# Attention block on eight cores: value bias through the output weights, middle parts on ScalarE, maxima rows placed by one transfer each

## The chip, the cores and the metric

One Trainium2 chip, eight cores, each working on its own 1024 tokens; the cores do not talk to each other. The metric is device time in microseconds (us) of the slowest core. A core has TensorE (PE in the profile; its weight loads are PEld), VectorE (DVE), ScalarE (ACT), GpSimd (POOL) and SyncE (SP), which only issues transfers here. ScalarE can issue transfers too.

## The reference

One sequence per core, `x` of 1024 x 256, 16 heads of width 16:

```python
x1 = layernorm(x) * g1 + b1
Q = x1 @ q_U @ q_V + q_b          # per head; K and V alike, with k_b and v_b
attn = softmax(causal(Q K^T / 4)) # 16 heads, 1024 x 1024
ctx = attn @ V
h = x + ctx @ out_U @ out_V + out_b
x2 = layernorm(h) * g2 + b2
h = h + gelu(x2 @ fc1_U @ fc1_V + fc1_b) @ fc2_U @ fc2_V + fc2_b
z = layernorm(x + h)
y = float8(z) @ float8(kernel) + bias     # products in f32, y in bf16
out = layernorm(z + y)
```

Since a row of `attn` sums to one, `attn @ (V + v_b)` is `attn @ V + v_b`, and `v_b` goes through the output weights as a constant row, `v_b @ out_U @ out_V`.

## The kernel before

The 1024 tokens are eight tiles of 128. Layer norm 1 and the projections run over two halves of 512 (`hf` 0 and 1). Attention runs over four chunks of queries, `CHUNKS` = 512, 256, 128 and 128 tokens, and in each over four groups of four heads, so there are sixteen blocks `b` = 0 to 15 (blocks 0 to 3 are the 512 first queries). The rest (output projection, MLP, quantized product, norms) runs by chunk, and its steps are laid between those of later blocks.

**Queries and keys.** They are kept as three bf16 parts that add up to the f32 value. For each of 8 results (`hf`, feature half `f`, `w` = query or key) PE computes the product (`qk`, L936), ScalarE writes the high part from the bank (`qk.hi`, L794), VectorE the remainder in f32 (L1154) and the middle part by a cast (L1157), and GpSimd the low part (L723). SyncE writes the three parts to a scratch in memory (`place`, L652) and fetches them back by six transfers for a half and a group of heads (`fetch`, L662) into `slots`, where each head has 112 rows: 16 spare rows (`PAD`) and 96 rows of parts.

**Row maxima.** For a block, PE computes all scores once (`max`, L961), VectorE takes row maxima (`max.out`, L1178 and L1181), GpSimd splits their negatives into three bf16 parts (`max_parts`, L754 to L761), PE turns these to 12 rows (three parts of four heads; `max_rows`, L900), ScalarE copies the rows to `m_rows` (L801), and SyncE puts the three rows of each head into the first spare query rows of that head by four transfers (`max_place`, L672). The spare key rows hold ones, so the second product of the scores (`scores`, L982; the causal mask added at L985) comes out with the maximum subtracted. PE waits for the block's placement at its first `scores`. Then ScalarE takes the exponential (`exp`, L813) and PE multiplies by the values (`values`, L1000).

**Queues.** Each engine runs its instructions in the order that `schedule()` writes at build time: a list scheduler over steps with a duration and a rank; the ranks are the table of numbers at the top of the file. It also puts idle matmuls of zeros (`warm`, L884) where it foresees a gap on PE. A transfer takes its place in the queue of the engine that issues it, and what stands behind it there waits until its own condition and its issue are over.

**Values.** `v` (L947) is computed two tiles at a time; VectorE adds `v_b` while it copies the bank to `vs` (L1162). GpSimd adds the output bias to `x` (`add_biases`, L731) before the output projection (L1018) is added to it (L1207).

**The end.** After the last `values`, chunk 3's own chain is left: output projection, norm 2 (its power on GpSimd, L714), MLP, norm 3, the split of chunk 1 to 3 into float8 steps (`quant`, L1223 to L1236 on VectorE; `quant_p`, L621 to L627, on GpSimd for chunks 0 to 2), the last product and norm 4.

## Time and profile before

| | us |
|---|---|
| median of 3 runs | 262.5 (261.61 to 262.89) |
| the profiled execution | 262.43 |
| its slowest core (5), first to last instruction | 260.6 |
| its other cores | 256.2 to 260.4 (core 4: 260.3) |
| PE busy / VectorE / ScalarE / GpSimd | 237.0 / 179.5 / 138.0 / 81.0 |

Durations below are of core 5 unless another is named. 1.8 us of the profiled time lie outside the span. A row of the time line gives a start, a duration, the engine, the line, the output and input by name, and in brackets how long the engine sat idle before and what ended that. A clock of 1.00 is TensorE at 2.4 GHz, 0.50 is 1.2 GHz. Two records of the trace are one f32 matmul.

### The profile page before, as it was taken

Reading aid. Unit: us, or ns where it says so; the run is one execution under the profiler, and the core shown is the slowest. Engines: PE = TensorE matmul, PEld = TensorE weight load, DVE = VectorE, ACT = ScalarE, POOL = GpSimd, SP = SyncE. Lnnn points to the kernel's source line nnn. Section 1 sums busy time; section 2 is a strip of 40 time slices with the busy share of each in tenths; the row PEclk is TensorE's granted clock in tenths of the full one; section 3 lists DMA queues with packets and bytes.
Section 4 is the critical chain, followed back from the end, with each engine's and each line's share of the span. In section 5 each row is a group of like instructions: output and inputs, shape, how many; then the busy total and the mean of one; then the engine's idle time right before and its main releaser. Section 6 shows DMA issues by size and latency. Waiting matters only on the chain.

```text
span 260.6 us, 6634 instructions; the slowest of 8 cores (256.2 to 260.6 us)
## 1 busy us (share of the span) xinstructions
PE 237.0 (91%) x2354; PEld 150.6 (58%) x2354; DVE 179.5 (69%) x555; ACT 138.0 (53%) x299; POOL 81.0 (31%) x148
## 2 busy tenths in 40 slices
PE   7999959979992999999998999999999989998970
PEld 7854734644441444565543455467777667887960
DVE  6628957998763387979437999996787710375893
ACT  0153222207671667738765065867878878782420
POOL 8855301588401000113100212188203010226321
PEclk9999988999997699999999999999999999999996
DMA  6997599937396000000000000000000200000011
GB/s 146 259 199 236 142 165 221 239 90 203 100 186 207 3 3 3 0 3 0 2 3 1 0 4 2 3 0 3 3 4 4 81 3 3 3 4 1 0 43 42
DMA packets 8145, 17.02 MB, mean 65 GB/s; under 512 B 1584, under 2 KB 5136, under 8 KB 7888
## 3 DMA queue, kind: packets, MB, share of 16 engines
q1 hardware_dynamic: 7968, 16.59, 26.1%
q8 instruction: 19, 0.31, 0.5%
q14 instruction: 14, 0.11, 0.2%
q10 hardware_dynamic: 144, 0.01, 0.0%
HBM read 12.30 MB, written 4.19 MB: 63 GB/s over the span
## 4 chain that ended last, share of the span: by engine, by line
PE 59%; DVE 12%; SPq 10%; issue 7%; DMA 6%; POOL 3%; ACT 2%; POOLq 0%; DVEq 0%; ACTq 0%
PE bank L982 10%; PE bank L961 9%; PE bank L1000 9%; SPq L662 7%; PE bank L900 5%; PE bank L936 5%; PE bank L884 5%; PE bank L1044 4%; PE bank L1050 4%; PE bank L1018 4%; SPq L672 3%; DMA slots<-scratch 2%; DMA slots<-m_rows 2%; DVE st L1123 2%; DMA scratch<-early_p 2%
## 5 line engine op out<-in xcount | busy, mean ns | idle before, releaser
L813 ACT ACTIVATE probs<-bank 128x512 f32<-128x512 f32 (+3 forms) x172 | 83.5, 527 | 41.2 <-PE bank L985 25.9
L1181 DVE CUSTOM_DVE_ANT_0 trash<-bank,mask 128x128 bf16<-128x128 f32 (+3 forms) x128 | 58.8, 485 | 20.7 <-PE bank L961 20.2
L982 PE MATMUL bank<-slots 112*128 112x128 bf16 (+3 forms) x400 | 57.5, 247 | 7.3 <-DMA slots<-m_rows 5.8
L961 PE MATMUL bank<-slots 112*128 112x512 bf16 (+1 forms) x192 | 50.9, 331 | 4.6 <-DMA slots<-scratch 3.1
L982 PEld LDWEIGHTS bank<-slots 112*128 112x128 bf16 x400 | 31.2, 98 | 34.3 <-ACT probs L813 18.4
L1178 DVE TENSOR_REDUCE mx<-bank 128x1 f32<-128x512 f32 x64 | 44.0, 687 | 9.9 <-PE bank L961 9.5
L1000 PE MATMUL bank<-probs,vs 128*17 128x128 f32 (+3 forms) x800 | 39.8, 322 | 0.0
L754 POOL TENSOR_SCALAR m_part<-mx 128x4 bf16<-128x4 f32 (+2 forms) x16 | 3.9, 244 | 96.3 <-DVE mx L1189 80.1
L961 PEld LDWEIGHTS bank<-slots 112*128 112x128 bf16 x192 | 17.2, 98 | 23.5 <-issue 9.0
L884 PE MATMUL bank<-warm_zero 128*128 128x128 bf16 x366 | 26.6, 232 | 1.6 <-DVE bank L1077 1.6
L884 PEld LDWEIGHTS bank<-warm_zero 128*128 128x128 bf16 x366 | 24.3, 105 | 3.4 <-DVE bank L1077 1.6
L985 PE MATMUL bank<-mask_t,ident_b 128*128 128x128 bf16 x128 | 23.8, 223 | 0.0
L1000 PEld LDWEIGHTS bank<-probs,vs 128*17 128x17 f32 x800 | 18.3, 97 | 9.2 <-issue 3.9
L723 POOL TENSOR_TENSOR early_p<-qk_rest,early_p 128x512 bf16<-128x512 f32 x8 | 9.4, 1170 | 24.7 <-DVE early_p L1157 24.7
L1050 PE MATMUL bank<-early_u,fc_w 128*128 128x128 f32 (+2 forms) x64 | 16.7, 386 | 0.1
L1044 PE MATMUL bank<-early_p,fc_w 128*128 128x128 f32 (+2 forms) x64 | 16.4, 389 | 0.2 <-ACT early_p L838 0.2
L714 POOL TENSOR_TENSOR rstd<-var_eps,half_neg 128x1 f32<-128x1 f32 (+2 forms) x14 | 11.0, 788 | 16.9 <-DVE var_eps L1135 16.5
L1197 DVE RECIPROCAL rden<-bank 128x4 f32<-128x4 f32 (+2 forms) x16 | 3.3, 204 | 18.3 <-PE bank L900 18.2
L848 ACT ACTIVATE early_u<-bank,cols 128x128 f32<-128x128 f32 (+2 forms) x32 | 13.4, 482 | 4.3 <-PE bank L1044 4.3
L794 ACT ACTIVATE early_p<-bank,cols 128x512 bf16<-128x512 f32 x8 | 5.5, 687 | 17.7 <-PE bank L936 17.7
L985 PEld LDWEIGHTS bank<-mask_t,ident_b 128*128 128x128 bf16 x128 | 12.7, 99 | 1.7 <-issue 0.9
L741 POOL TENSOR_TENSOR x<-x,early_x 128x256 f32<-128x256 f32 (+2 forms) x4 | 5.1, 1282 | 22.1 <-DVE early_x L1207 22.1
(115 smaller groups left out, 323.7 us busy)
## 6 DMA issues: line engine op xcount, KB each, us to landing
scratch<-early_p SPq DMA_DIRECT2D x8, 384.0 KB, 5.2
slots<-scratch SPq DMA_DIRECT2D x16, 192.0 KB, 4.1
slots<-scratch SPq DMA_DIRECT2D x16, 128.0 KB, 4.3
fc_w<-fc SPq DMA_DIRECT2D x1, 1280.0 KB, 7.7
x<-hidden SPq DMA_DIRECT2D x2, 512.0 KB, 11.7
slots<-scratch SPq DMA_DIRECT2D x16, 64.0 KB, 4.3
early_u<-q_fold SPq DMA_DIRECT2D x2, 432.0 KB, 10.6
early_u<-k_fold SPq DMA_DIRECT2D x2, 432.0 KB, 12.1
```

Source lines behind the costliest of these rows:

```text
L662: sp.dma_start(slots[p0:p0 + 2 * DH * n:2, w, hf, g * HG:(g + 1) * HG, :].rearrange("p h s -> p (h s)"), src.rearrange("n h s -> n (h s)") ...
L813: act.activation(p[:, u * at_once:(u + 1) * at_once, lo:w], ps[:, :, lo:w], ACT.Exp, scale=SCALE).then_inc(exp_done, 1)
L848: act.activation(hid(c)[:, f, :], psum("fc1_v", c, f)[:, 0:w], ACT.Gelu_apprx_tanh, bias=fc1b[:, f:f + 1]).then_inc(gelu_ok, 1)
L884: pe.matmul(bank[PO][:, 0:P], warm_zero[:, :], warm_zero[:, :], start=True, stop=True)
L961: pe.matmul(dst[:, 0:k1 - k0], queries(slice(0, KM), g * HG + hh, i * P, P), keys(slice(0, KM), g * HG + hh, k0, k1 - k0), start=True, sto ...
L982: last = pe.matmul(dst[:, k * w + lo:(k + 1) * w], keys(slice(0, KM), h, j * P, P), queries(slice(0, KM), h, q0 + lo, w - lo), start=True, ...
L985: last = pe.matmul(dst[:, k * w + lo:k * w + lo + P], ident_b[:, :], mask_t[:, :], start=False, stop=True)
L1000: last = pe.matmul(bank[po][32 * hh:32 * hh + DH + 1, lo:w], vs[:, jj, g * HG + hh, :], p[:, hh, lo:w], start=(jj == 0), stop=(jj == key_s ...
L1044: pe.matmul(dst[:, 0:w], w1v[:, f * P:(f + 1) * P], u_mem[:, place_of(c)], start=True, stop=True).then_inc(hid_pe, 1)
L1050: last = pe.matmul(dst[:, 0:CHUNKS[c][1]], w2u[:, f, :], hid(c)[:, f, :], start=(f == 0), stop=(f == F - 1))
L1178: dve.tensor_reduce(dst, a[:, :], AX.X, ALU.max).then_inc(row_max, 1)
L1181: dve.tensor_tensor_reduce(trash[:, k % TRASH, 0:w], a[:, 0:w], mask[:, HALF - w:HALF], 1.0, 3.0 * NEG, ALU.add, ALU.max, dst).then_inc(ro ...
```

## The change

1. **Value bias.** VectorE no longer adds `v_b`; ScalarE copies the bank (`v.out`). GpSimd spreads `v_b` to `vb_wide`, PE multiplies it by the folded output weights (`bias_o`, two f32 matmuls of 256 columns), VectorE adds the result to the output bias row. `add_biases` waits for that. The row transfer is shorter by 256 columns.
2. **Middle parts.** The cast of the remainder moves from VectorE to ScalarE (`qk.mid`), behind a new hand-over; GpSimd and `place` wait for it.
3. **Maxima rows.** All 12 rows go to each of the block's four heads, in one transfer of 12 rows x 4 heads. Which rows count is now in the spare key rows: a pattern `head_of` with ones in the three rows of each head. GpSimd builds it at the start (a fill and two selects of 16 x 2048), ScalarE copies it to the four groups of the first half at the start, GpSimd to those of the second half behind the first `max_parts` (`late_rows`). Two of GpSimd's three fills of 16 x 4096 f32 go; the third moves to where the last one was.
4. **Queues.** The placements of blocks 0 to 3 are issued by ScalarE, right behind its copy of the rows; those of blocks 4 to 15 stay with SyncE. The load of the MLP weights (`fc_w`) waits for the copy of block 3's rows.
5. **Order.** The rank table is another, so `schedule()` writes another order; steps move between others on every engine, the amount of work does not change but for 1 to 4 and the fillers.

```diff
-                step("qk.rest", a, "dve", 1230, rank, ...)
-                step("qk.lo", a, "pool", 1200, rank, [("qk.rest", a)])
+                step("qk.rest", a, "dve", 620, rank, ...)
+                step("qk.mid", a, "act", 520, rank, [("qk.rest", a)])
+                step("qk.lo", a, "pool", 1200, rank, [("qk.mid", a)])
...
-            step("v.out", (pr,), "dve", 660, RANK_V[hf], [("v", (pr,)), "row"])
+            step("v.out", (pr,), "act", 560, RANK_V[hf], [("v", (pr,))])
...
-        step("max_place", (b,), "sp", 2750, early - RANK_CHAIN, [("max_rows.out", (b,))])
+        step("max_place", (b,), "sp" if b >= G else "act", 640, early - RANK_CHAIN, [("max_rows.out", (b,))])
...
-                for hh in range(HG):
-                    sp.dma_start(queries(slice(0, MROWS), g * HG + hh, q0, w), m_rows[MROWS * hh:MROWS * (hh + 1), b % 2, 0:w]).then_inc(m_placed[b], 16)
+                dst = slots[0:MROWS * HG, 0, q0 // HALF, g * HG:(g + 1) * HG, q0 % HALF:q0 % HALF + w]
+                sp.dma_start(dst, m_rows[:, b % 2:b % 2 + 1, 0:w].broadcast_to([MROWS * HG, HG, w])).then_inc(m_placed[b], 16)
+
+            def load_fc():
+                sp.wait_ge(mt_sb, G)
+                sp.dma_start(fc_w[:, :], fc).then_inc(loaded["fc"], 16)
...
-            pool.memset(slots[0:PAD, 1, 0, :, :].bitcast(F32), ONES).then_inc(rows_ok, 1)
-            pool.memset(slots[0:PAD, 0, 1, :, :].bitcast(F32), 0.0).then_inc(rows_ok, 1)
+            pool.memset(head_of[:, :, :].bitcast(F32), ONES).then_inc(head_ok, 1)
+            pool.wait_ge(head_ok, 1)
+            pool.affine_select(out=head_of[:, :, :], in_=head_of[:, :, :], compare_op=ALU.is_ge, fill=0.0,
+                               base=0, pattern=[[-MROWS, HG], [0, HALF]], channel_multiplier=1).then_inc(head_ok, 1)
...
+            def late_rows(g):
+                pool.tensor_copy(head_rows(1, g), head_of[:, :, :].rearrange("p h s -> p (h s)").bitcast(F32)).then_inc(heads_placed[1], 1)
...
+            act.wait_ge(head_ok, 3)
+            for g in range(G):
+                act.activation(head_rows(0, g), head_of[:, :, :].rearrange("p h s -> p (h s)").bitcast(F32), ACT.Copy).then_inc(heads_placed[0], 1)
...
+            def qk_middle(hf, f, w):
+                k = th("qk.rest", hf, f, w)
+                need(act, qk_r, k)
+                act.activation(part_of(f, w, 1), qk_rest[:, (k - 1) % 2, :], ACT.Copy).then_inc(qk_mid, 1)
...
+            def max_place(b):
+                if b >= G:
+                    return
...
+                act.wait_ge(mt_sb, th("max_rows", b))
+                dst = slots[0:MROWS * HG, 0, q0 // HALF, g * HG:(g + 1) * HG, q0 % HALF:q0 % HALF + w]
+                act.dma_start(dst, m_rows[:, b % 2:b % 2 + 1, 0:w].broadcast_to([MROWS * HG, HG, w])).then_inc(m_placed[b], 16)
...
+            def bias_o():
...
+                for c in range(C):
+                    last = pe.matmul(dst[:, 0:D], vb_wide[:, c, :], wo[:, c, :], start=(c == 0), stop=(c == C - 1))
+                last.then_inc(bo_pe, 1)
```

**SyncE's queue from the parts of the second half on.** `scratch<-early_p` is a `place`, `slots<-scratch` with 48, 32 and 16 rows a `fetch`, `slots<-m_rows` a `max_place`. Before:

```order
L652 DMA scratch<-early_p 128x3x512 x4
L672 DMA slots<-m_rows 3x512 x4
L662 DMA slots<-scratch 48x2048 x2
L662 DMA slots<-scratch 32x2048 x2
L662 DMA slots<-scratch 16x2048 x2
...
L672 DMA slots<-m_rows 3x512 x4
...
L665 DMA fc_w<-fc 128x2560
L672 DMA slots<-m_rows 3x512 x8
L672 DMA slots<-m_rows 3x256 x16
```

And of the changed kernel:

```order
L668 DMA scratch<-early_p 128x3x512 x4
L678 DMA slots<-scratch 48x2048 x2
L678 DMA slots<-scratch 32x2048 x2
L678 DMA slots<-scratch 16x2048 x2
...
L692 DMA fc_w<-fc 128x2560
L688 DMA slots<-m_rows 12x4x256 x4
L688 DMA slots<-m_rows 12x4x128 x8
```

No placement stands between or behind the 24 fetch transfers of the second half any more.

**ScalarE at the first blocks.** `vs` is the copy of the values, `m_rows` the copy of the maxima rows, `probs` an exponential. Before:

```order
L794 ACTIVATE early_p<-bank,cols 128x512 x4
L801 ACTIVATE m_rows<-bank 12x512
L813 ACTIVATE probs<-bank 128x512 x4
L813 ACTIVATE probs<-bank 128x384 x4
L801 ACTIVATE m_rows<-bank 12x512
L813 ACTIVATE probs<-bank 128x256 x4
```

And of the changed kernel:

```order
L821 ACTIVATE vs<-bank 128x32x16 x2
L847 ACTIVATE m_rows<-bank 12x512
L856 DMA slots<-m_rows 12x4x512
L868 ACTIVATE probs<-bank 128x512 x4
L868 ACTIVATE probs<-bank 128x384 x4
L868 ACTIVATE probs<-bank 128x256
L847 ACTIVATE m_rows<-bank 12x512
L856 DMA slots<-m_rows 12x4x512
```

The transfer stands behind each copy and ahead of the exponentials that follow.

**TensorE between the value products and the first `max`.** `wv,early_x` is `v`, `wo,vb_wide` is `bias_o`, `ident,early_x` turns the normed second half, `warm_zero` are fillers. Before:

```order
L900 MATMUL bank<-ident,o_sb 128x128 x4
L884 MATMUL bank<-warm_zero 128x128 x16
L947 MATMUL bank<-wv,early_x 128x256 x8
L900 MATMUL bank<-ident,early_x 128x128 x8
L961 MATMUL bank<-slots 128x128
```

And of the changed kernel:

```order
L1011 MATMUL bank<-wv,early_x 128x256 x8
L987 MATMUL bank<-wo,vb_wide 128x256 x2
L939 MATMUL bank<-warm_zero 128x128 x5
L955 MATMUL bank<-ident,early_x 128x128 x8
L939 MATMUL bank<-warm_zero 128x128 x22
L1027 MATMUL bank<-slots 128x128
```

The product of the bias and 27 fillers now stand between `v` and the first `max`, the 16 fillers ahead of `v` are gone.

## Rows read from the trace of the kernel before

**Rows 1.** The page: TensorE's granted clock in 40 slices.

```profile
PEclk9999988999997699999999999999999999999996
```

**Rows 2.** Stretches, core 5: length, busy time of PE, PEld, DVE, ACT, POOL, clock, DMA.

```profile
90.00:229.00 139.00, 136.04 (x1506) 83.58 (x1498) 97.39 (x292) 95.08 (x200) 29.23 (x71) 1.00 0.02 6
...
88.00:89.00 1.00, 1.00 (x9) 0.55 (x8) 0.25 (x2) 0.85 (x3) 0.00 (x0) 0.57 0.00 0
```

**Rows 3.** TensorE's time line: blocks' first scores (L982), turned maxima rows (L900), core 5.

```profile
58.55 0.38 PE L982 MATMUL bank<-slots 112*128 112x512 bf16 x1 [0.89 <-DMA slots<-m_rows]
...
63.81 0.39 PE L900 MATMUL bank<-ident_b,m_part 128*12 128x128 bf16 x4
...
69.58 0.38 PE L982 MATMUL bank<-slots 112*128 112x512 bf16 x1 [0.29 <-DMA slots<-m_rows]
...
84.27 0.59 PE L982 MATMUL bank<-slots 112*128 112x512 bf16 x1 [4.64 <-DMA slots<-m_rows]
...
88.09 0.59 PE L900 MATMUL bank<-ident_b,m_part 128*12 128x128 bf16 x4
...
95.73 0.38 PE L982 MATMUL bank<-slots 112*128 112x512 bf16 x1
```

**Rows 4.** ScalarE's time line, the copies of maxima rows, core 5.

```profile
53.82 0.59 ACT L801 ACTIVATE m_rows<-bank 12x512 bf16<-12x512 bf16 x1 [4.64 <-PE bank L900]
...
72.20 0.57 ACT L801 ACTIVATE m_rows<-bank 12x512 bf16<-12x512 bf16 x1
```

**Rows 5.** SyncE's time line, core 5.

```profile
54.43 2.93 SPq L672 DMA_DIRECT2D slots<-m_rows  x4
...
68.43 7.72 SPq L662 DMA_DIRECT2D slots<-scratch  x12
76.19 0.57 SPq L665 DMA_DIRECT2D fc_w<-fc  x1
76.81 23.82 SPq L672 DMA_DIRECT2D slots<-m_rows  x10
```

**Rows 6.** The chain that ended last, core 5: start, us, what.

```profile
79.11 5.02 DMA slots<-m_rows
```

**Rows 7.** Time line of the start, GpSimd, ScalarE and VectorE, core 5.

```profile
1.72 0.29 POOL L692 TENSOR_SCALAR_AFFINE_SELECT ident_b<-ident_b 128x128 bf16<-128x128 bf16 x1
1.96 3.50 POOL L694 MEMSET slots<- 16x4096 f32 x1
...
13.86 0.78 ACT L786 ACTIVATE early_x<-bank,cols 128x512 f32<-128x512 f32 x1 [3.97 <-PE bank L900]
...
22.28 0.43 DVE L1157 CAST early_p<-qk_rest 128x512 bf16<-128x512 f32 x1
...
22.50 0.69 ACT L794 ACTIVATE early_p<-bank,cols 128x512 bf16<-128x512 f32 x1 [1.03 <-PE bank L936]
...
22.79 1.16 POOL L723 TENSOR_TENSOR early_p<-qk_rest,early_p 128x512 bf16<-128x512 f32 x1 [1.11 <-DVE early_p L1157]
```

**Rows 8.** Who waited for whom: us in total, times, longest.

```profile
PEld bank L982 <- ACT probs L813: 18.4, 47, 1.2
```

**Rows 9.** TensorE's first `max`, core 5, then core 3.

```profile
37.00 0.49 PE L961 MATMUL bank<-slots 112*128 112x128 bf16 x3 [3.05 <-DMA slots<-scratch]
...
36.35 0.49 PE L961 MATMUL bank<-slots 112*128 112x128 bf16 x3 [2.11 <-DMA slots<-scratch]
```

**Rows 10.** Stretches: core 5 from 40, then core 3 from 38; columns as before.

```profile
40.00:41.00 1.00, 1.00 (x3) 0.33 (x2) 0.00 (x0) 0.00 (x0) 0.00 (x0) 0.50 0.94 275
...
38.00:39.00 1.00, 1.00 (x3) 0.29 (x2) 1.00 (x3) 0.00 (x0) 0.00 (x0) 1.00 1.00 131
```

**Rows 11.** Time line of the end, GpSimd and VectorE, core 5.

```profile
236.67 0.74 POOL L714 TENSOR_TENSOR rstd<-var_eps,half_neg 128x1 f32<-128x1 f32 x1
...
235.88 0.15 DVE L1135 TENSOR_SCALAR var_eps<-mv 128x1 f32<-128x1 f32 x1
```

**Rows 12.** The page's transfers: queue, count, size, us from issue to landing.

```profile
fc_w<-fc SPq DMA_DIRECT2D x1, 1280.0 KB, 7.7
```

120 lines of the change are left out of this document (74 added, 46 removed).

## The prediction

> **What bounds the kernel now.** The page comes first: by the table above TensorE is busy for 237.0 of 260.6 us, but the row of the granted clock has two dents, at the sixth and seventh slice and from the twelfth on, where it was idle and then slow [rows 1]. So I looked for the waits of TensorE with the time line and found where they stand. From 90 to 229 us it is busy for 136.04 of 139 us [rows 2]: there only less TensorE work or fewer gaps could help, and at most 3 us. The one large wait is at the first scores of block 2: 4.64 us, ended by the placement of the maxima rows [rows 3]. SyncE's time line tells why. ScalarE had those rows ready at 72.77 [rows 4], but the four transfers stood behind twelve fetch transfers (68.43 to 76.15) and the load of the MLP weights; they were issued from 76.81 on [rows 5] and landed 5.02 us after the last of them was out [rows 6]. For 11.4 us finished rows lay in a queue. All eight cores show this wait. After it TensorE works at 1.2 GHz: clock 0.57 still in the stretch from 88 to 89, so full speed is back near 88.9 [rows 2], and a 112x512 matmul takes 0.59 instead of 0.38 us [rows 3].
>
> **The change part by part**, as a sum on the profiled execution of 262.43 us (span 260.6; the median of the runs is 262.5, so the same to 0.1 us). Every term is a step of core 5.
>
> Block 2's wait. In the new order its placement is issued by ScalarE about 0.1 us behind its copy. Scores of block 2 are reached some 9.7 us after those of block 1 (69.58 to 79.3 [rows 3]), and the copy is over at 72.77; one issue costs 0.64 us (SyncE's rows: 2.93 us for four, 0.73 with its gap [rows 5]). Even with the worst landing of the trace, 5.02 us, the rows are there at 78.6, before TensorE asks. The wait goes: -4.64. So does the slow stretch behind it, 84.27 to 88.9, half lost: -2.15 (bounds -1.9 and -2.3).
>
> Block 0's placement. Four issues of 2.93 us in all become one [rows 5], worth at most 2.3 us, and VectorE is freed of four casts of 0.43 [rows 7] and of two value copies in this stretch. But thirteen `max` of block 1 stand ahead of the first scores in TensorE's queue, and VectorE paces them, so not all of it is had: -1.5 (0 to -2.3).
>
> Block 1's placement gets tighter. TensorE now has about 4.0 us of work between the turning of its rows (63.81 [rows 3]) and its first scores, for before it had 5.8 us (to 69.58) and the new order asks for block 1 ahead of the last `values` of block 0. The chain needs 0.39 for the turning, 0.59 for the copy [rows 3, 4], 0.64 for the issue, 0.2 for hand-overs, so 1.8 us plus the landing. Landing from issue lay at 1.8 us for blocks 0 and 1 (last issue near 56.7, TensorE released at 58.55; 67.7 and 69.58 [rows 3, 5]) and at 5.0 for block 2 behind the MLP weights. The fetches are in full flow now, so I take 3.0: +0.8 (0 to +2.8).
>
> ScalarE's four issues. Each holds it for 0.64 us and lets nothing of the exponentials pass meanwhile. Block 0's falls where ScalarE idled for 4.64 us [rows 4]; the other three are 2.2 us with the hand-over, and TensorE waits for exponentials in short pieces all along (18.4 us in 47 waits [rows 8]). It has `max` work between, so half of it: +1.0 (0 to +2.2).
>
> The start. The middle part is 0.69 us on ScalarE (its copies of that size) for 0.43 on VectorE, plus one more hand-over [rows 7]; both writes that the first fetch waits for go this way: +0.3. The fill and two selects of the head pattern, and ScalarE's four copies of 16x1024, come ahead of ScalarE's first real work at 13.86 [rows 7]. A fill of 4096 columns took 3.50, so one of 1024 is 0.9. A select of 128 columns took 0.29: taken wholly by column it would be 4.6 us for 2048, at the rate of a fill 1.75 us plus its fixed part; I take 1.9 us each, nearer to the fill, since rows of 128 columns are mostly fixed cost. Then the pattern is ready at 2.0 + 0.9 + 3.8 = 6.7, and four copies of some 1.0 us are over at 10.8: hidden by TensorE's own start. Its cover is 3.0 us; beyond it each us is lost (bound +2.4).
>
> The first `max`. On core 5 TensorE idled 3.05 us before it and then ran at half clock from 37.8 to 41 (0.50); core 3 idled 2.11 us and stayed at 1.00 [rows 9, 10]. The new order has the bias product (0.86 us, two f32 matmuls of 256 columns) and 27 fillers there, for 16 fewer ahead of `v`: idle falls to about 1.8 us, nearest to core 3. That is worth 3.3 us at half clock, 1.65, on core 5, but core 4 never had the slow stretch and is as long (260.3), so for the slowest core: -0.5 (0 to -1.65). The 0.86 us themselves lie in the idle time; without it they would cost 0.86.
>
> At no cost: the value copies and the other casts on ScalarE (it idles for most of 37 to 53), the wide copy of `v_b` and GpSimd's moved fill (done long before the first low part), the shorter row transfer, the late load of the MLP weights (needed only near 125), the single transfer for blocks 4 to 15 (none of them is waited for).
>
> The middle, 90 to 229. Another order of the same work. TensorE has 2.96 us of gaps: 0 (-1.5 to +1.5).
>
> The end. On GpSimd norm 2's power for chunk 3 ran at 236.67, 0.64 us after its input was ready (0.15 from 235.88), behind two steps of chunk 1's split and the residual add [rows 11]. In the new order chunk 1's MLP result is asked of TensorE some 2 us nearer the start relative to the last `values`, so the split is done sooner, and the residual add stands behind the power: -0.8 (0 to -1.5).
>
> The sum: -4.64 - 2.15 - 1.5 + 0.8 + 1.0 + 0.3 - 0.5 - 0.8 = -7.5. 262.4 - 7.5 = **254.9 us**. All bounds to the good give about 249, which asks for every one at once; the middle case lies between 251 and 258.
>
> **The rivals.**
>
> *The second queue brings little because the engines that move the data are the same.* For it speaks that the transfer share is high while fetches run, and that a placement took 5.0 us behind other traffic [rows 6]; against it that the 5.0 us were spent behind 1.3 MB in its own queue. Then every placement of blocks 0 to 3 lands 5.0 us after its issue: block 0 gains 0 instead of 1.5, block 1 waits 2.8 instead of 0.8, and block 2 still does not wait. 254.9 + 1.5 + 2.0 = 258.4, and with one more slow stretch behind block 1's wait 260. The Trainium skill has a rule of this kind ("DMA: Bandwidth & Descriptors", Issuing engines are not separate DMA queues): transfers started from several engines run on the same 16 DMA engines, and issuing them in parallel saves only the sequencer's time, usually small beside the transfer. By that rule this case would be the likely one; here the trace shows the sequencer's share as the larger, 4.0 us of waiting and 2.3 us of issuing against 5.0 of landing [rows 5, 6].
>
> *The wait moves to block 3.* The MLP weights (1.3 MB, 7.7 us to landing [rows 12]) now start at the moment at which block 3's rows are copied. TensorE has 7.1 us from the end of that turning (88.6) to block 3's first scores (95.73) [rows 3]; chain and landing need 1.4 + 5.0, so it is just in time; at a landing of 7.7 it waits 2.0 us and loses 1 to 2 us of clock: 258 to 259.
>
> *GpSimd becomes the bound; slower than before.* One mechanism: its wide operations on 16 rows go at the rate of a two-input row, 1.16 us for 512 columns or 2.3 ns a column [rows 7], or worse. Two selects are then 9.4 us and more, the pattern is ready at 12.3, ScalarE's copies end at 16.4 instead of 13.86: +2.5. And the four `late_rows` copies of 1024 columns are 9.4 us instead of about 4.4, ahead of block 1's `max_parts`, so TensorE waits some 4.5 us at the turning of block 1's rows and loses 2.2 of clock. 254.9 + 2.5 + 4.5 + 2.2 = 264.1, slower. It decides from 1.7 ns a column on; at a fill's 0.85 ns [rows 7] there is none of it. The trace has no wide one-input copy on GpSimd, hence a chance. The Trainium skill ("GPSIMD Engine Reference", Engine selection) puts one-input work there at roughly line rate and two-input work at half; by that rule this rival would not come.
>
> *The new order costs in the middle or at the end* what it saves in front: a gap of 3 us more in the stretch that is now 98% busy, and no gain at the end: 259 and up to 262.
>
> **How the numbers follow.** Forecast 0.68; same engines 0.12; block 3 0.06; GpSimd 0.06; order 0.08. The likeliest is the forecast, 254.9. A range of 8 in 10 takes the forecast's own span from 250.8 and the second and third case up to 260.2. What this kernel's measurement can tell from no change is about 0.5%, 1.3 us. Faster by more than that: the first three cases and half of the last, 0.68 + 0.12 + 0.06 + 0.03 = 0.89, and I give 0.88. Within it: 0.06. Slower: 0.06.
>
> **What would show it.** Right: no wait of TensorE over 1 us for `slots<-m_rows` in blocks 1 to 3, one dent of the clock row fewer, block 0's first scores 1 to 2 us sooner, span near 253. Each step wrong: a wait at block 1's first scores (landing), at block 3's (weights), at the turning of block 1's rows with GpSimd as releaser (`late_rows`), ScalarE's first activation of `early_x` later than 14 us (the pattern), more than 4 us of TensorE gaps in the middle. The prediction as a whole would be wrong if blocks 0 to 3 are paced by ScalarE once its queue carries the issues, so that the wait is gone and the time with it is not.

## The result, and the profile of the changed kernel

The change makes the kernel slower, by 1.3 to 2.5%, where I had forecast it faster. Some executions, such as the one of 279.79 us here and eight of the ten of e3 below (the other two took 261.64 and 262.30), have four cores that run longer at a lower granted clock, and are no measure of a kernel.

| | before | changed |
|---|---|---|
| median, us | 262.06 (261.21 to 262.89) | 266.70 (265.71 to 279.79) |
| ratio, 95% interval | 1 | 1.0189 (1.0132 to 1.0246) |
| profiled execution, us | 262.43 | 265.71 |
| its slowest core, span, us | core 5, 260.6 | core 7, 264.0 |
| spans of the cores, us | 256.2 to 260.6 | 258.0 to 264.0 |

The forecast of 254.9 us missed by 11.8, and the range ended at 260.2. The largest gain that I had counted came: block 2's wait is gone. Other waits stand in its place. The page's clock row of the changed kernel has its dents from the ninth slice on, and three where [rows 1] has two:

```profile
PEclk9999999977979988999999999999999999999997
```

TensorE's time line, core 7, has the blocks' first scores (now L1048) and the turned maxima rows (L955), as [rows 3] of before:

```profile
56.97 0.59 PE L1048 MATMUL bank<-slots 112*128 112x512 bf16 x1 [3.30 <-DMA slots<-m_rows]
...
64.42 0.39 PE L955 MATMUL bank<-ident_b,m_part 128*12 128x128 bf16 x4
...
72.47 0.38 PE L1048 MATMUL bank<-slots 112*128 112x512 bf16 x1 [3.46 <-DMA slots<-m_rows]
...
84.45 0.39 PE L1048 MATMUL bank<-slots 112*128 112x512 bf16 x1
...
88.41 0.39 PE L955 MATMUL bank<-ident_b,m_part 128*12 128x128 bf16 x4
...
97.03 0.42 PE L1048 MATMUL bank<-slots 112*128 112x512 bf16 x1 [2.55 <-DMA slots<-m_rows]
```

Block 2 (84.45) doesn't wait. Blocks 0, 1 and 3 do, 9.31 us together, against 5.82 in [rows 3]. The other cores are of the same kind: 2.4 to 3.9 us at block 0, 1.2 to 3.6 at block 1, 0.8 to 2.6 at block 3. Behind each wait of core 7 the clock falls to 1.2 GHz for a while. The stretches of core 7 (length, busy time of the engines, clock, DMA share, GB/s):

```profile
57.00:63.00 6.00, 6.00 (x25) 2.53 (x29) 2.87 (x13) 3.73 (x7) 2.24 (x8) 0.50 0.84 206
72.00:77.00 5.00, 4.53 (x28) 2.59 (x29) 2.38 (x11) 2.88 (x5) 1.81 (x7) 0.66 0.02 5
97.00:101.00 4.00, 3.97 (x23) 1.93 (x24) 1.50 (x7) 2.65 (x5) 1.05 (x5) 0.57 0.00 0
```

Taken as lost clock that is 6 x 0.50 + 5 x 0.34 + 4 x 0.43 = 6.4 us. ScalarE, as [rows 4] of before, does what I had forecast of it. It issues each transfer behind its copy (L847), 0.60 us after the copy's start:

```profile
51.59 1.29 ACTq L856 DMA_DIRECT2D slots<-m_rows  x1
64.95 0.57 ACT L847 ACTIVATE m_rows<-bank 12x512 bf16<-12x512 bf16 x1
65.55 0.82 ACTq L856 DMA_DIRECT2D slots<-m_rows  x1
...
89.50 0.79 ACTq L856 DMA_DIRECT2D slots<-m_rows  x1
```

But SyncE ([rows 5] of before) is now held by nothing: all 24 fetches of the second half go out in one row, and the MLP weights in the same moment as block 3's rows:

```profile
53.86 15.09 SPq L678 DMA_DIRECT2D slots<-scratch  x24
89.50 0.36 SPq L692 DMA_DIRECT2D fc_w<-fc  x1
```

The chain of waits (start, us, what), where [rows 6] had one piece:

```profile
51.59 5.24 DMA slots<-m_rows
...
65.55 6.78 DMA slots<-m_rows
...
89.50 7.39 DMA slots<-m_rows
```

The issue is prompt and the landing is late. I had taken 3.0 us of landing for block 1; it was 6.78.

The two traces are compared stage by stage. I cut the span at the starts of ScalarE's copies of the output of blocks 3, 11 and 15 (`out_copy`): 106.83, 197.31 and 229.16 before (core 5), 110.03, 199.59 and 233.82 now (core 7). TensorE's clock is full in the first two of the stretches behind them. The stretches (length, busy time of the engines, clock, DMA share, GB/s), before, then changed:

```profile
106.80:197.30 90.50, 88.55 (x904) 52.78 (x903) 71.70 (x207) 59.24 (x119) 23.86 (x53) 1.00 0.01 2
197.30:229.20 31.90, 30.90 (x454) 23.55 (x451) 12.81 (x43) 25.38 (x54) 4.32 (x13) 1.00 0.07 19
229.20:260.60 31.40, 22.07 (x252) 19.93 (x252) 21.41 (x62) 11.26 (x36) 11.20 (x14) 0.93 0.05 19
```

```profile
110.00:199.60 89.60, 86.25 (x885) 51.82 (x885) 69.49 (x196) 57.97 (x115) 22.64 (x53) 1.00 0.01 3
199.60:233.80 34.20, 32.87 (x471) 24.72 (x470) 16.99 (x56) 28.22 (x57) 5.04 (x14) 1.00 0.05 19
233.80:264.00 30.20, 21.94 (x248) 19.84 (x248) 18.87 (x57) 11.57 (x36) 10.44 (x13) 0.95 0.05 18
```

| stage | before | changed | difference |
|---|---|---|---|
| to block 3's copy | 106.83 | 110.03 | +3.20 |
| from block 3's to block 11's | 90.48 | 89.56 | -0.92 |
| from block 11's to block 15's | 31.85 | 34.23 | +2.38 |
| from there to the end | 31.44 | 30.18 | -1.26 |

In the first stretch TensorE is busy for 2.3 us less, in the second for 2.0 more: the MLP's last product of chunk 0 and the turnings of chunk 1 now stand behind block 11's last values instead of ahead of them. Its gaps grow by 1.4 and 0.3 us, and shrink by 1.1 at the end, where the work is the same. Together the three stages are +0.2 us. The loss is in the first row. (These are the slowest cores of two executions; over all eight cores block 3's copy starts at 102.7 to 106.9 before and at 102.6 to 110.0 now.)

### The profile page after: what moved, and what is told of

Its sections match the earlier page's. It is cut to its first block, busy times and chain, and to the rows that moved or that the text cites. A ratio compares the mean times of both kernels' runs of the same rounds, so it can differ in the third digit from the quotient of the medians.

```text
span 264.0 us, 6595 instructions; the slowest of 8 cores (258.0 to 264.0 us)
## 1 busy us (share of the span) xinstructions
PE 238.2 (90%) x2347; PEld 151.1 (57%) x2347; DVE 174.6 (66%) x544; ACT 150.8 (57%) x315; POOL 82.4 (31%) x155
## 4 chain that ended last, share of the span: by engine, by line
PE 64%; DVE 10%; DMA 10%; issue 8%; ACT 3%; POOL 3%; ACTq 0%; POOLq 0%; DVEq 0%
PE bank L1048 12%; PE bank L1027 11%; PE bank L1066 10%; DMA slots<-m_rows 7%; PE bank L1000 5%; PE bank L955 5%; PE bank L1110 4%; PE bank L1084 4%; PE bank L1116 3%; DMA x<-hidden 3%; PE bank L1011 3%; PE bank L1051 2%; DVE st L1189 2%; ACT probs L868 2%; POOL rstd L742 1%
## 5 line engine op out<-in xcount | busy, mean ns | idle before, releaser
L1048 PE MATMUL bank<-slots 112*128 112x128 bf16 (+3 forms) x400 | 59.9, 251 | 10.2 <-DMA slots<-m_rows 9.3
L1027 PE MATMUL bank<-slots 112*128 112x512 bf16 (+1 forms) x192 | 52.7, 340 | 2.8 <-DVE mx L1241 1.4
L1048 PEld LDWEIGHTS bank<-slots 112*128 112x128 bf16 x400 | 32.3, 98 | 36.1 <-ACT probs L868 14.8
L1241 DVE TENSOR_REDUCE mx<-bank 128x1 f32<-128x512 f32 x64 | 43.9, 686 | 11.4 <-PE bank L1027 9.6
L1066 PE MATMUL bank<-probs,vs 128*17 128x128 f32 (+3 forms) x800 | 40.4, 325 | 0.5 <-ACT probs L868 0.5
L1027 PEld LDWEIGHTS bank<-slots 112*128 112x128 bf16 x192 | 17.8, 101 | 22.4 <-issue 5.0
L939 PE MATMUL bank<-warm_zero 128*128 128x128 bf16 x355 | 24.6, 228 | 1.6 <-DVE bank L1143 1.6
L1051 PE MATMUL bank<-mask_t,ident_b 128*128 128x128 bf16 x128 | 24.7, 230 | 0.0
L939 PEld LDWEIGHTS bank<-warm_zero 128*128 128x128 bf16 x355 | 22.7, 103 | 3.1 <-DVE bank L1143 1.6
L742 POOL TENSOR_TENSOR rstd<-var_eps,half_neg 128x1 f32<-128x1 f32 (+2 forms) x14 | 10.8, 774 | 26.8 <-DVE var_eps L1201 26.4
L1116 PE MATMUL bank<-early_u,fc_w 128*128 128x128 f32 (+2 forms) x64 | 16.1, 387 | 0.0
L1110 PEld LDWEIGHTS bank<-early_p,fc_w 128*128 128x128 f32 x64 | 8.9, 190 | 4.8 <-ACT early_u L903 3.5
L1116 PEld LDWEIGHTS bank<-early_u,fc_w 128*128 128x128 f32 x64 | 9.4, 191 | 3.5 <-issue 3.4
## 6 DMA issues: line engine op xcount, KB each, us to landing
early_u<-k_fold SPq DMA_DIRECT2D x2, 432.0 KB, 11.8
```

What stands on the lines that cost most here:

```text
L742: pool.tensor_tensor(rstd[n][:, group], var_eps[n][:, group], half_neg[:, group], ALU.pow).then_inc(ln[n]["rstd"], 1)
L939: pe.matmul(bank[PO][:, 0:P], warm_zero[:, :], warm_zero[:, :], start=True, stop=True)
L1027: pe.matmul(dst[:, 0:k1 - k0], queries(slice(0, KM), g * HG + hh, i * P, P), keys(slice(0, KM), g * HG + hh, k0, k1 - k0), start=True, sto ...
L1048: last = pe.matmul(dst[:, k * w + lo:(k + 1) * w], keys(slice(0, KM), h, j * P, P), queries(slice(0, KM), h, q0 + lo, w - lo), start=True, ...
L1051: last = pe.matmul(dst[:, k * w + lo:k * w + lo + P], ident_b[:, :], mask_t[:, :], start=False, stop=True)
L1066: last = pe.matmul(bank[po][32 * hh:32 * hh + DH + 1, lo:w], vs[:, jj, g * HG + hh, :], p[:, hh, lo:w], start=(jj == 0), stop=(jj == key_s ...
```

## The experiments

Two theories stood at first. **A**: a placement's landing depends on what else the core's transfers do at that time, and the new order asks for the rows earlier. **B**: ScalarE's new work (issues, casts, value copies) delays blocks 0 to 3. The wait on TensorE is read from its time line each time. "Fourth copy" is block 3's `out_copy`. The changed kernel is the base unless said otherwise.

**e1, old order.** Before's table of ranks in the changed kernel:

```diff
-RANK_FIRST = -1909.062
+RANK_FIRST = -569.415
...
```

> The changed kernel with the rank table of the kernel before; everything else of the change stays. Theory A (the landing of the placements is what costs, 4.4 to 7.4 us on ScalarE's queue beside other transfers, and the new order asks for them too early and costs 2.4 us between blocks 11 and 15): with the old order block 1's scores stand behind the last values of block 0, so the waits for placements shrink, and the late stretch goes back to 31.9 us: 258 to 261. Theory B (ScalarE's new work, the casts, copies and issues, is what costs): as slow as the changed kernel, 265 to 267.

261.27 us, ratio 0.9993 (0.9964 to 1.0022). Block 0 waits 2.0 to 3.5 us, block 1 at most 1.0, no later one. Fourth copy at 102.4 to 104.3. All of ScalarE's new work is in this kernel, so B alone isn't the loss. The stretch from block 3's copy to block 11's is 92.3, 1.8 over before: with the changed step durations the same ranks give another order.

**e2, new order alone.** The kernel before with the changed table.

```diff
-RANK_FIRST = -569.415
+RANK_FIRST = -1909.062
...
```

> The kernel before with the rank table of the changed one, nothing else. Theory A: block 2's wait for its placement behind the fetches stays or grows, and the late stretch is 2 us longer: 264 to 267. Theory B: the order is harmless, 261 to 263.

271.77 us, ratio 1.0396 (1.0351 to 1.0440), worse than expected. The wait is now at block 3, 4.2 to 6.4 us. On core 5 its rows were copied at 89.35 and stood behind twelve fetches and the weights until 95.34; SyncE's time line, then TensorE's:

```profile
86.75 7.77 SPq L662 DMA_DIRECT2D slots<-scratch  x12
94.56 0.74 SPq L665 DMA_DIRECT2D fc_w<-fc  x1
95.34 5.54 SPq L672 DMA_DIRECT2D slots<-m_rows  x8
```

```profile
101.88 0.58 PE L982 MATMUL bank<-slots 112*128 112x512 bf16 x1 [4.84 <-DMA slots<-m_rows]
```

So the new table is no gain in the old kernel: finished rows stand behind bulk transfers again, now those of block 3. It says less of the changed kernel's order, for with the old step durations the same table writes another one: on core 5 the second half's parts are written from 67.9 us on, against 45.6 on that core in the changed kernel.

**e3, fetches held.** The second half's fetches wait until block 0's (block 1's) rows have landed.

```diff
+                if hf == 1:
+                    sp.wait_ge(m_placed[f], 16)
```

> The changed kernel, but SyncE starts the first two groups' fetches of the second half only once block 0's placement has landed, and the last two once block 1's has. Theory A in its form 'the fetches delay the placements': block 1's placement lands in 2 to 3 us instead of 4.5 to 6.9, its wait of 1.2 to 3.6 us goes, block 0's shrinks in part (writes of the parts are still moving): 262 to 264.5. If the landing is long for its own sake (48 pieces from 12 rows): landings stay at 5 to 7 and the time at 266 to 268.

263.20 us, ratio 1.0083 (1.0043 to 1.0124), a time on which I build nothing. The waits are read on cores 4 to 7. Block 1's is gone on three of them; on the fourth it is 0.46 us, with 0.61 at block 2. Block 0's (0.8 to 2.1) and block 3's (0.8 to 2.6) stay. Fetches beside block 1's rows made these late.

**e4, MLP weights early.** They start right behind the last fetch.

```diff
             def load_fc():
-                sp.wait_ge(mt_sb, G)
                 sp.dma_start(fc_w[:, :], fc).then_inc(loaded["fc"], 16)
```

> The changed kernel with the load of the MLP weights right behind the last fetch, not waiting for block 3's rows. Block 3's placement (5.7 to 7.5 us to landing now) should land in 2 to 3 us, its wait of 2.5 us and the slow clock behind it go: 262.5 to 264.5 by theory A. If the landing is long for its own sake, no change: 266 to 267. Block 2's placement must not land later than its scores ask.

262.33 us, ratio 1.0036 (0.9999 to 1.0072). Block 3's wait is gone on all cores, block 0's (1.5 to 4.8) stays, and block 1's (1.6 to 3.4) on seven of the eight. So block 3's rows were late for the weights beside them.

**e5, both.**

> The changed kernel with both edits tried singly: the fetches of the second half are held until block 0's (then block 1's) maxima rows have landed, and the MLP weights start behind the last fetch instead of beside block 3's rows. Theory A (rows land late because other transfers of the core are in flight; each of blocks 0, 1 and 3 is late for that reason): no wait of TensorE for the maxima rows at blocks 1 to 3, 1 to 4 us left at block 0, fourth out_copy near 100 to 103 us on every core, blocks 11 to 15 still 34.2 and the tail 30.2, spans 254 to 257, time 256 to 259 us, that is 4 to 5 us under the kernel before. Theory C (the two repairs only move the wait to the next block): a wait of 2 us and more comes back at block 2 or 3 and the time stays at 261 to 263.

259.82 us, ratio 0.9907 (0.9859 to 0.9955). Blocks 1 and 3 don't wait; block 0 waits 0.7 to 4.8 us, and 0.2 to 1.2 come back at block 2 on four cores. Spans 249.4 to 257.9: the cores on which block 0 waits long are the long ones. A holds, C mostly not, but I had expected 256 to 259. On cores 2, 3, 6 and 7 block 0's rows landed 2.81 to 2.84 us after their issue on ScalarE's queue, since the fetches waited for them; ScalarE, then TensorE, core 7:

```profile
54.39 1.27 ACTq L857 DMA_DIRECT2D slots<-m_rows  x1
```

```profile
57.23 0.38 PE L1049 MATMUL bank<-slots 112*128 112x512 bf16 x1 [0.77 <-DMA slots<-m_rows]
```

So a landing from ScalarE's queue is not late by itself. On the other four cores it took 4.0 to 6.9 us.

**e6, an exchange on SyncE.** The kernel before; nothing is moved but block 2's placement, ahead of the fetch of the last four heads.

```diff
     ORDER, BANKS = schedule()
+    ORDER.remove(("max_place", (2,)))
+    ORDER.insert(ORDER.index(("fetch", (1, 3))), ("max_place", (2,)))
```

> The kernel before, with one exchange in SyncE's order: block 2's four placement transfers ahead of the fetch of the second half's last four heads (and so ahead of the MLP weights), nothing else changed, no second queue. If the 4.6 us at block 2 were time spent queued behind work on SyncE: issue at 72.8 to 75.7 instead of 76.8, landing 2 to 4 us later, wait of 0 to 1 us at block 2, no half clock behind it, oc3 near 98 to 101, time 255 to 258 us. If the transfers in flight decide (landing 5 us and more beside the first fetches): wait of 1.5 to 3 us, 258 to 260 us. If the queue had no share in it: 261 to 262 us.

256.56 us, ratio 0.9766 (0.9694 to 0.9838). SyncE's time line, core 1:

```profile
65.48 3.90 SPq L664 DMA_DIRECT2D slots<-scratch  x6
70.22 2.92 SPq L674 DMA_DIRECT2D slots<-m_rows  x4
73.19 3.62 SPq L664 DMA_DIRECT2D slots<-scratch  x6
76.85 0.57 SPq L667 DMA_DIRECT2D fc_w<-fc  x1
```

Block 2's rows go out at 70.22 instead of 76.81 [rows 5]; no core waits at blocks 1 to 3, and the fourth copy is at 96.0 to 99.5. My reading of what bounds the kernel was right, and two lines take nearly all of what I had promised of the whole change.

**e7, the second queue in the kernel before.** ScalarE issues the four transfers of each of blocks 0 to 3.

```diff
...
+            def max_place(b):
+                if b >= G:
+                    return
...
+                act.wait_ge(mt_sb, th("max_rows", b))
+                for hh in range(HG):
+                    act.dma_start(queries(slice(0, MROWS), g * HG + hh, q0, w), m_rows[MROWS * hh:MROWS * (hh + 1), b % 2, 0:w]).then_inc(m_placed[b], 16)
```

> The kernel before, with only the issues of the first four blocks moved: ScalarE issues each block's four placement transfers right behind its copy, in the old order of work, old 3-row transfers, old value bias and old casts. My prediction's view of the second queue: block 2's wait gone, landing 2 to 3 us from the last issue, 256 to 258 us. Theory A: landings of 4 to 7 us beside the fetches, so waits of 1 to 3 us at blocks 1 or 2 remain; with ScalarE held 2.6 us by four issues a block 258 to 261 us.

270.52 us, ratio 1.0310 (1.0236 to 1.0384): both theories had it wrong. Blocks 1 to 3 don't wait for their rows at all (block 0 does, 2.1 to 4.0 us). Instead ScalarE is away, and TensorE waits for exponentials; ScalarE's time line, then TensorE's, core 1:

```profile
78.48 2.87 ACTq L815 DMA_DIRECT2D slots<-m_rows  x4
```

```profile
82.00 0.34 PE L996 MATMUL bank<-slots 112*128 112x384 bf16 x1 [2.58 <-ACT probs L827]
```

From one block's output copy to the next it is 14.5 and 15.3 us instead of 10.3 and 11.3 (e6). An issue of ScalarE's isn't hidden there: on every core TensorE waits 2.8, 2.6 and 2.4 us for exponentials at blocks 1, 2 and 3, and half clock follows (0.57 from 84 to 88 on core 1).

**e8, the changed kernel, rows on SyncE's queue.** One transfer a block, in the changed order, all from SyncE; the fetches behind wait with it.

```diff
             def max_place(b):
-                if b < G:
-                    return
                 c, g = BLOCKS[b]
...
-                if b >= G:
+                if b >= 0:
                     return
```

> The changed kernel, with the one placement transfer of each of blocks 0 to 3 issued by SyncE at the same place of the order instead of by ScalarE. SyncE then waits for block 1's rows with the fetches of the last eight heads of the second half behind it, so these start later. Theory A (the traffic in flight sets the landing, not the queue): block 1's wait shrinks from 1.2 to 3.6 to 0 to 1.5 us, since half the fetches are held back; block 0's and block 3's stay; 261 to 264 us against 266.7. If a queue of its own is what gets the rows through: waits at blocks 0 to 3 longer than in the changed kernel, over 267 us.

258.16 us, ratio 0.9824 (0.9745 to 0.9904), 8.5 us under the changed kernel. No waits at blocks 1 to 3; block 0 waits 0.8 to 5.6. The MLP weights still start at block 3's rows, but behind them (83.19 for the rows, 84.06 for the weights, core 7), and block 3 doesn't wait. The second queue, which I had counted as the gain of this change, is its loss, together with what it lets loose; this run doesn't part the two.

**e9, all but the queue and the order.** e8 with before's table and the exchange of e6.

```diff
-RANK_FIRST = -1909.062
+RANK_FIRST = -569.415
...
+    ORDER.insert(ORDER.index(("fetch", (1, 3))), ("max_place", (2,)))
```

> The changed kernel in the old order of work (before's table) with the rows of every block placed by SyncE, block 2's ahead of the second half's last four heads: so value bias, middle casts, twelve rows and key pattern of the change on top of the kernel of the exchange (256.56 us). If those parts are as cheap as I forecast: block 0's chain shorter by 2.3 us of issuing but b0's landing longer, sum 255 to 258 us, block 0's wait 1 to 4 us, no wait at blocks 1 to 3. Theory D (the twelve-row transfer itself lands late, 5 us and more, since it moves 48 pieces at once instead of four times 3): block 0 waits 2 to 5 us with a half-clock stretch behind, fourth out_copy near 98 to 102, 258 to 261 us.

257.57 us, ratio 0.9873 (0.9823 to 0.9922). Block 0's wait is 0.6 to 0.8 us on all cores. SyncE and TensorE, core 1:

```profile
53.08 0.99 SPq L688 DMA_DIRECT2D slots<-m_rows  x1
```

```profile
55.95 0.38 PE L1048 MATMUL bank<-slots 112*128 112x512 bf16 x1 [0.75 <-DMA slots<-m_rows]
```

That is 2.87 us from issue to release, where four transfers took 4.12 (54.43 to 58.55, [rows 3, 5]), though they move 12 KB and the one moves 48. Theory D (the shape makes it late) falls.

**e10, four transfers of three rows,** else as e9.

```diff
+                for hh in range(HG):
+                    sp.dma_start(slots[MROWS * hh:MROWS * (hh + 1), 0, q0 // HALF, g * HG + hh, q0 % HALF:q0 % HALF + w], m_rows[MROWS * hh:MROWS * (hh + 1), b % 2, 0:w]).then_inc(m_placed[b], 16)
```

> The same, but each block's rows go in four transfers of three rows as in the kernel before (the key pattern stays; the other nine rows of a head keep their zeros). It leaves value bias, middle casts and key pattern of the change alone. Theory D: block 0's wait as in the exchange kernel, 0.9 to 2.0 us, and 1 to 3 us less time than the run with one transfer. Theory E (block 0's rows are late because of the writes to scratch still in flight, whatever the shape): waits of 1 to 5 us that differ from core to core as with one transfer, time within 1 us of that run. If value bias and casts cost nothing, 255 to 257 us; if they cost the start, the first scores come later than 54.5 to 58.2 us by that.

259.85 us, ratio 0.9946 (0.9894 to 0.9999), by the medians 2.3 us more than with one. Block 0 waits 1.9 to 3.3, and on seven of the eight cores its release is 4.1 to 4.2 us behind the first issue, against 2.83 to 2.87 in e9.

**e11, the same in the changed order.**

> The changed kernel with its own order, all rows placed by SyncE in four transfers of three rows each. Against the run with one transfer on SyncE (258.16 us, block 0 waits 0.8 to 5.6): theory D block 0 waits 1 to 3 us, 255 to 258 us; theory E no better, and with 2.9 us of issues instead of 0.9 ahead of the landing 258 to 261 us, with 0 to 1.5 us of waiting at block 1.

258.85 us, ratio 0.9902 (0.9865 to 0.9938), against 258.16 with one: no difference beyond the intervals. Block 0 waits 2.0 to 2.6, without the long waits of e8, and blocks 1 and 2 0.2 to 1.0.

**e12, only the exchange and the twelve rows** on the kernel before. Value bias, casts and order are its own; I put GpSimd's four pattern copies behind block 0's `max_parts`.

```diff
+    for g in range(G):
+        ORDER.insert(ORDER.index(("max_parts", (0,))) + 1, ("late_rows", (G - 1 - g,)))
...
+                sp.dma_start(dst, m_rows[:, b % 2:b % 2 + 1, 0:w].broadcast_to([MROWS * HG, HG, w])).then_inc(m_placed[b], 16)
```

> The kernel before in its own order, with SyncE's exchange (block 2's rows ahead of the fetch of the last four heads) and, of the change, only the twelve rows in one transfer with the key pattern copied by engines, on SyncE's queue; no second queue, old value bias and casts. In the run that had this transfer and SyncE's queue TensorE was released 2.85 us after the issue at block 0 on all eight cores, against 4.12 with four transfers. So against the exchange alone (256.56 us, ratio 0.9766) block 0 gains 1.2 us or less: 254.5 to 256.5 us, block 0's wait near 0.6, none at blocks 1 to 3, 90.5 and 31.85 us in the later blocks as before. If the fills and copies of the pattern cost the start (the two selects, ScalarE's four copies), the first scores come no sooner than 54.5 to 58.2 us and the time is 256.5 to 258.

259.04 us, ratio 0.9876 (0.9806 to 0.9946), 2.5 us worse than expected. GpSimd, then TensorE, core 6:

```profile
53.44 3.00 POOL L740 COPY slots<-head_of 16x1024 f32<-16x1024 f32 x3
```

```profile
65.69 0.59 PE L921 MATMUL bank<-ident_b,m_part 128*12 128x128 bf16 x4 [3.48 <-POOL m_part L778]
```

Six cores show this wait, 3.4 to 3.5 us. The copies (three of the four in this window) and ten bias additions behind them are ahead of block 1's `max_parts` here, where the changed kernel has the same copies and four additions: the mechanism of my third rival, by what stands in the queue and not by its rate.

**e13, the pattern copied later,** behind block 2's `max_parts`.

```diff
-        ORDER.insert(ORDER.index(("max_parts", (0,))) + 1, ("late_rows", (G - 1 - g,)))
+        ORDER.insert(ORDER.index(("max_parts", (2,))) + 1, ("late_rows", (G - 1 - g,)))
```

> The run before in its own order with the exchange and one twelve-row transfer (259.04 us), with one thing mended: there GpSimd's four pattern copies stood ahead of block 1's max_parts, so TensorE waited 3.5 us for them at 65.7; here they stand behind block 2's max_parts, where GpSimd idled. If that is all that cost it: no wait of TensorE for m_part over 1 us, block 0's wait near 0.6 us, 254.5 to 256.5 us, 1 us or so under the exchange alone. If the single transfer brings nothing: the same as the exchange alone, or over.

256.12 us, ratio 0.9788 (0.9761 to 0.9815). The wait for `m_part` is gone. Four cores don't wait at block 0 at all, the others 0.5 to 2.8 us. SyncE on core 3, then on core 4, and core 4's TensorE:

```profile
45.71 6.19 SPq L661 DMA_DIRECT2D scratch<-early_p  x4
54.22 0.99 SPq L681 DMA_DIRECT2D slots<-m_rows  x1
...
46.17 3.10 SPq L661 DMA_DIRECT2D scratch<-early_p  x4
51.60 0.99 SPq L681 DMA_DIRECT2D slots<-m_rows  x1
```

```profile
57.62 0.58 PE L1005 MATMUL bank<-slots 112*128 112x512 bf16 x1 [2.79 <-DMA slots<-m_rows]
```

Both cores issue the rows 2.3 us after the last write's issue. Where the four writes of 384 KB went out over 6.2 us, TensorE didn't have to wait; where they went out within 3.1, it was released 6.0 us after the issue. In this run the cores with 3.1 to 4.0 us (0, 1, 4) landed after 4.8 to 6.0. It isn't a rule without exception: in e9 core 2 wrote within 2.75 us and was released in 2.85, but there the rows were issued 3.3 us after the last write's issue. No run varies the writes alone, so this is an observation and not a shown cause.

**e14, only the queue:** e13 with the rows of blocks 0 to 3 issued by ScalarE, while SyncE still waits at the same places.

```diff
                 sp.wait_ge(mt_sb, th("max_rows", b))
+                if b < G:
+                    return
...
+                act.wait_ge(mt_sb, th("max_rows", b))
...
+                act.dma_start(dst, m_rows[:, b % 2:b % 2 + 1, 0:w].broadcast_to([MROWS * HG, HG, w])).then_inc(m_placed[b], 16)
```

> The same kernel, and only the queue differs: the rows of blocks 0 to 3 are issued by ScalarE right behind its copy, while SyncE still waits at the same places for those copies, so the fetches behind stay held as before. If the second queue by itself makes rows land late: block 0's release 4 us and more behind the issue against 2.85, waits at blocks 1 to 3 too, 2 to 5 us more than its pair. If it is only the traffic, which is the same here: the pair's time plus ScalarE's own issues, 0.3 to 0.5 us a block, so 0 to 2 us more.

257.52 us, ratio 0.9842 (0.9804 to 0.9879), 1.4 us over e13. Block 0 waits 0.4 to 2.3, no other block waits for rows. From block 0's output copy to block 1's it is 11.0 us instead of 10.3, to block 2's 11.8 instead of 11.2. ScalarE, core 3:

```profile
72.34 0.57 ACT L824 ACTIVATE m_rows<-bank 12x512 bf16<-12x512 bf16 x1
72.94 0.83 ACTq L833 DMA_DIRECT2D slots<-m_rows  x1
73.88 2.67 ACT L845 ACTIVATE probs<-bank 128x384 f32<-128x384 f32 x6 [0.96 <-ACT m_rows L824]
```

The exponentials start 0.96 us after the copy instead of at once. With the fetches held as before, a queue of its own costs ScalarE's time, and nothing else shows.

**e15, the fetches let loose:** e14 without SyncE's waits.

```diff
-                sp.wait_ge(mt_sb, th("max_rows", b))
                 if b < G:
                     return
+                sp.wait_ge(mt_sb, th("max_rows", b))
```

> The same, with SyncE's waits for those copies gone too, so all 24 fetches of the second half and the MLP weights go out as fast as SyncE issues them. If traffic let loose beside the rows is what delays them: 2 to 5 us more than the held run, with waits of TensorE for the maxima rows at blocks 1 and 2. If the hold made no difference: the same time as the held run.

258.90 us, ratio 0.9883 (0.9843 to 0.9924), 1.1 us over e14; the intervals overlap. Five cores now wait at block 1, 0.2 to 1.0 us. SyncE, ScalarE and TensorE, core 1:

```profile
52.79 15.15 SPq L671 DMA_DIRECT2D slots<-scratch  x24
```

```profile
66.82 0.80 ACTq L833 DMA_DIRECT2D slots<-m_rows  x1
```

```profile
73.17 0.38 PE L1016 MATMUL bank<-slots 112*128 112x512 bf16 x1 [1.01 <-DMA slots<-m_rows]
```

That is 6.35 us from issue to release, as late as in the changed kernel, but the old order asks for these rows only at 72.16, 5.96 us after their copy's start; the changed one asked 4.06 us after it (64.95 to 69.01).

**e16, the exchange again,** beside the three above.

> The exchange on SyncE alone once more, beside the three runs above on the same chip: 255 to 257.5 us (256.56 before), so that the single transfer and the queue are each read against it.

254.82 us, ratio 0.9751 (0.9708 to 0.9794), the fastest of all, 6.5 us under the kernel before.

Placed side by side, by their ratios times 262:

| step | us |
|---|---|
| before, with the exchange (e16) | -6.5 |
| one transfer of twelve rows, key pattern (e13) | +1.0 |
| ScalarE's queue, fetches held (e14) | +1.4 |
| fetches let loose (e15) | +1.1 |
| value bias, casts, later MLP weights, and the order that the old ranks give with them (e1) | +2.9 |
| the new ranks (changed kernel) | +5.1 |

The steps are differences from one run to the next, so their sum, +5.0, is the measured one by construction. Each has 1.2 to 1.7 us of uncertainty, so the three from e13 to e15 are shown together (+3.5), and none but the second reaches its own. The last step depends on the queue: on SyncE's queue the new ranks cost nothing (e8, 0.9824, against e9, 0.9873).

## Why the prediction was wrong

The step that failed is the landing of the rows from the second queue. I had sized it at 3.0 us for block 1, at a gain for block 0, and had put the MLP weights beside block 3's rows under "at no cost". On core 7 the rows of these blocks landed after 6.78, 5.24 and 7.39 us.

**What bounds the kernel: right.** Rows that lay finished in a queue made block 2's wait of 4.64 us. (Of the 11.4 us that I put down to the queue, 4.0 were spent in it, 2.3 on issuing and 5.0 on landing. TensorE was ready for block 2 at 79.63, not 79.3, and the clock row's second dent begins at the thirteenth slice. None of this moves the sum.) e6 shows it by itself: 6.1 and 6.5 us from that alone, where I had counted 6.8 for wait and clock.

**Block 2's wait in the changed kernel: right.** It is gone on all cores.

**Block 1's landing: +0.8 forecast, 5.2 measured.** "The fetches are in full flow now, so I take 3.0: +0.8". It landed 6.78 us after its issue on core 7 (4.5 to 6.9 over the cores), beside 24 fetches without a pause. TensorE waited 3.46 us and lost 1.7 of clock, so 5.2 in place of 0.8, above my bound of 2.8. I had bounded the landing by the worst of core 5 in the old trace, 5.02. But in that trace the rows and the bulk shared one queue, and SyncE had stopped for the rows; it held no row for the case that the change makes. It did hold a warning on other cores: block 0's rows were released 5.30 and 5.92 us after their first issue on cores 7 and 4, against the 4.12 of core 5, and I had read core 5 alone. The 4.0 us of cover in the forecast were right (4.6 on core 7).

**Block 3: put at nothing, and a rival that came with the rest.** The sum has no term for it. As a rival I had given it 0.06 and a wait of 2.0 at a landing of 7.7. It landed in 7.39, waited 2.55 and lost 1.7 of clock. e4 takes it away. My sum had the rivals as exclusive cases, while "same engines" and "block 3" are one mechanism, transfers beside other transfers, and could only come together. Together they were 258.4, 1.6 for the slow stretch and 3.5 for block 3, so 263.5: beyond my range, and slower than before.

**Block 0: -1.5 forecast, +2.4 of waiting measured, and 3.0 of slow clock.** This is the largest of the misses. One transfer is indeed 1.27 us quicker where nothing disturbs it (e9). From ScalarE's queue it was released 4.5 to 6.0 us after issue, over the cores, where the four took 4.1 to 5.9: nothing gained. My sign of being right, first scores 1 to 2 us sooner, came between the two slowest cores (58.55 to 56.97) by luck of the core: over all eight their mean is 56.5 before and 56.9 now, and the copy of block 0's rows starts at 51.3 in both, so the freed VectorE brought nothing there either. And in the new order TensorE asks sooner: at 53.67, 2.7 us after the copy's start, against 57.66, 3.8 after it, before. Part of it is the fetches right behind: cores 4 and 5, with the writes to scratch issued over 5.2 and 5.6 us, waited 2.6 and 2.4, and in e5, where the fetches are held, the cores with writes over 4.7 to 5.7 us waited 0.7 to 0.8. The longest part is not cleared up by queue or shape, since e8, e5 and e13 have it too on some cores. It goes with the writes to scratch issued close together; its cause stays open.

**Same engines: the rival nearest to what came.** The Trainium skill has the rule that I had weighed there ("DMA: Bandwidth & Descriptors", Issuing engines are not separate DMA queues): transfers started by different engines run on the same DMA engines, interleaved. The runs agree: 48 KB landed in 2.81 to 2.84 us from ScalarE's queue (e5, four cores) and in 2.83 to 2.87 from SyncE's (e9), and in 5.24 to 7.39 beside the bulk. The other half of the Trainium skill's rule, that issuing from several engines saves only the sequencer's time, usually small beside the transfer, must be read with care here: what block 2's rows lost was 4.0 us of standing behind other issues, more than the 2.8 of an undisturbed landing; but this is cured by the order on the one queue.

**ScalarE's issues: +1.0 forecast, about right.** e14 against e13 has 0.75 us at block 1 and 0.6 at block 2, with 1.4 in all (interval 0.2 to 2.6). e7 shows the price where four are issued in a row.

**The start, +0.3: right where it can be read.** The selects took 1.92 and 1.90 us (1.9 forecast), ScalarE's copies ended at 10.85 (10.8), the first `early_x` came 0.24 later than in [rows 7]. GpSimd, then ScalarE, core 7:

```profile
3.03 1.92 POOL L716 TENSOR_SCALAR_AFFINE_SELECT head_of<-head_of 16x2048 bf16<-16x2048 bf16 x1
...
50.34 3.98 POOL L754 COPY slots<-head_of 16x1024 f32<-16x1024 f32 x4
```

```profile
6.95 3.90 ACT L806 ACTIVATE slots<-head_of 16x1024 f32<-16x1024 f32 x4 [4.43 <-POOL head_of L719]
...
14.10 0.78 ACT L827 ACTIVATE early_x<-bank,cols 128x512 f32<-128x512 f32 x1 [3.25 <-PE bank L955]
```

A wide one-input copy on GpSimd takes 0.97 ns a column, against 2.3 of a two-input row [rows 7]. The Trainium skill's page "GPSIMD Engine Reference", Engine selection, speaks of about line rate for the one and half for the other; these rows agree in direction. So the third rival did not come, but e12 shows how near it was: in the changed kernel the four copies stood ahead of an idle time of 3.38 us, with six more bias additions behind them they cost 3.5 us of TensorE's time.

**The first `max`, -0.5: half right.** Its waits, 0.16 to 3.05 us over the cores, are gone, and so is the clock's first dent, which only cores 5 and 6 had. But on no core does it come sooner. TensorE, core 7, before and changed:

```profile
35.46 0.49 PE L961 MATMUL bank<-slots 112*128 112x128 bf16 x3 [1.21 <-DMA slots<-scratch]
```

```profile
36.41 0.50 PE L1027 MATMUL bank<-slots 112*128 112x128 bf16 x3
```

Over the cores it is 0.4 to 1.8 us later, 1.1 in the mean, with TensorE busy on its own queue in place of waiting: more stands ahead of it than the idle time held. By the copy of block 0's rows, 51.3 in the mean of both, nothing is left of gain or loss.

**Value bias and casts, "at no cost": not separately shown.** e9 against e13 has 2.2 us for them together with the order that the planner makes of them, 1.8 of it between block 3's and block 11's copies. How much is the work itself stays open.

**The middle, 0: measured -0.92 and +2.38, so +1.46,** at the edge of my bound of 1.5. Of the two figures 2 us are work passed on over a stage border, and the sum is 1.7 us more of gaps less a few tenths of work. TensorE's gaps are 4.7 us there, over the 4 that I had named as a sign against this step.

**The end, -0.8: right in kind, -1.26 measured.** Norm 2's power for the last chunk starts 0.09 us after its input (240.54 + 0.15), against 0.64 in [rows 11]; VectorE, then GpSimd:

```profile
240.54 0.15 DVE L1201 TENSOR_SCALAR var_eps<-mv 128x1 f32<-128x1 f32 x1
```

```profile
240.78 0.56 POOL L742 TENSOR_TENSOR rstd<-var_eps,half_neg 128x1 f32<-128x1 f32 x1 [0.26 <-DVE var_eps L1201]
```

The stage is 1.26 us shorter, with TensorE's work in it the same.

The three landing terms alone are 15.5 us above their forecasts (6.9 at block 0, 4.4 at block 1, 4.25 at block 3), against a miss of 10.9 in the span; waits and lost clock on one core do not add up to its time one for one, and what offset the rest is not shown. The chances had a slip too: the first three cases and half of the last are 0.90, not 0.89.
